# Query weights and attention rows laid at small offsets in SBUF from the operands that they meet on TensorE

## What was changed

The query weights, one tensor for the high halves and one for the low, become four tensors each, one for each query head of a group, with small unused gaps ahead of each pair. The attention rows, with four slots each for the high and the low half, become four tensors each, with gaps of 4, 8, 16 and 28 floats ahead of the pairs. The unused 120 floats behind `vcur` go, the 128 columns of ones move into a part of `eb` that is free at that time, and the place ahead of `nfy` and `woh1` grows by 8 floats. So `sw`, `eb`, `qT` and all that lies behind them move too. The instructions, their order and their waits stay as they were.

```diff
-        ones = sb("ones", [128, 128])
...
         kcur = sb("kcur", [128, 2, 512])
         vcur = sb("vcur", [128, B, DH + 1])
-        sb("vcur_end", [128, 120])
         sw = sb("sw", [128, 2, 512])
         eb = sb("eb", [128, 2, 512])
+        ones = eb[:, 1, 0:128]
         qT = sb("qT", [128, 2, G, 512])
...
-        wqh = sb("wqh", [128, G, KT, 128], f32r)
-        wql = sb("wql", [128, G, KT, 128], f32r)
+        wqh, wql = [], []
+        for g in range(G):
+            sb(f"wq_gap{g}", [128, 16 if g == 0 else 8])
+            wqh.append(sb(f"wqh{g}", [128, KT, 128], f32r))
+            wql.append(sb(f"wql{g}", [128, KT, 128], f32r))
...
-        ath = sb("ath", [128, 4, 512], f32r)
-        atl = sb("atl", [128, 4, 512], f32r)
+        ath, atl = [], []
+        for i, gap in enumerate((4, 8, 16, 28)):
+            sb(f"at_gap{i}", [128, gap])
+            ath.append(sb(f"ath{i}", [128, 512], f32r))
+            atl.append(sb(f"atl{i}", [128, 512], f32r))
...
-        sb("ffn_place", [128, 6144])
+        sb("ffn_place", [128, 6152])
...
-                    nc.tensor.matmul(o, wqh[:, g, k, :], xh[:, k, cs], start=k == 0, stop=False)
+                    nc.tensor.matmul(o, wqh[g][:, k, :], xh[:, k, cs], start=k == 0, stop=False)
...
-                    ah, al = ath[:, slot, g * 128:(g + 1) * 128], atl[:, slot, g * 128:(g + 1) * 128]
+                    ah, al = ath[slot][:, g * 128:(g + 1) * 128], atl[slot][:, g * 128:(g + 1) * 128]
```

More of the change, by code:

```diff
@@ L240, in parts @@
                 return wch[n // 4 - 4][:, k, :], wcl[n // 4 - 4][:, k, :]
-            return wqh[:, k, :, :].rearrange("p k n -> p (k n)"), wql[:, k, :, :].rearrange("p k n -> p (k n)")
+            return wqh[k][:, :, :].rearrange("p k n -> p (k n)"), wql[k][:, :, :].rearrange("p k n -> p (k n)")
         STAGED = 20
@@ L513, in q_unit @@
                 for k in range(KT):
-                    nc.tensor.matmul(o, wqh[:, g, k, :], xh[:, k, cs], start=k == 0, stop=False)
-                    nc.tensor.matmul(o, wqh[:, g, k, :], xl[:, k, cs], start=False, stop=False)
-                    last = nc.tensor.matmul(o, wql[:, g, k, :], xh[:, k, cs], start=False, stop=k == KT - 1)
+                    nc.tensor.matmul(o, wqh[g][:, k, :], xh[:, k, cs], start=k == 0, stop=False)
+                    nc.tensor.matmul(o, wqh[g][:, k, :], xl[:, k, cs], start=False, stop=False)
+                    last = nc.tensor.matmul(o, wql[g][:, k, :], xh[:, k, cs], start=False, stop=k == KT - 1)
                 last.then_inc(proj_done, 1)
@@ L753, in high @@
                 if n < 36:
-                    hi = woh0[:, slot, :] if n < 32 else flat(wqh[:, slot, :, :])
+                    hi = woh0[:, slot, :] if n < 32 else flat(wqh[slot][:, :, :])
                     act.wait_ge(*((vproj_done, 8) if n < 32 else (proj_done, NK + 5 + slot)))
@@ L758, in high @@
                     if n % 8 < 4:
-                        hi = flat(wqh[:, slot, :, :])
+                        hi = flat(wqh[slot][:, :, :])
                         act.wait_ge(proj_done, NK + 8 * kv + 5 + slot)
@@ L841, in head @@
                     wait(act, out_done, j - 3)
-                    nc.scalar.activation(ath[:, j % 4, :], trp[:, :], ACT.Copy).then_inc(at_hi, 1)
+                    nc.scalar.activation(ath[j % 4][:, :], trp[:, :], ACT.Copy).then_inc(at_hi, 1)
                     for c, i in signs[1:]:
@@ L1138, in head @@
                     dve.wait_ge(at_hi, j + 1)
-                    nc.vector.tensor_tensor(atl[:, j % 4, :], trp[:, :], as_f32(ath[:, j % 4, :]),
+                    nc.vector.tensor_tensor(atl[j % 4][:, :], trp[:, :], as_f32(ath[j % 4][:, :]),
                                             ALU.subtract).then_inc(at_lo, 1)
@@ L1216, in weight_low @@
                 if n >= 32 and n % 8 < 4:
-                    hi, lo = flat(wqh[:, slot, :, :]), flat(wql[:, slot, :, :])
+                    hi, lo = flat(wqh[slot][:, :, :]), flat(wql[slot][:, :, :])
                 else:
```

## The computation

```python
def block(x, ctx, mask, Wq, Wk, Wv, Wo, w1, w2, w3):
    n = layernorm(x)
    q, k, v = rope(n @ Wq), rope(ctx @ Wk), ctx @ Wv          # 32, 8 and 8 heads of 128
    logits = 30 * tanh(einsum('btkgd,bTkd->bkgtT', q, k) * 0.0884 / 30)
    w = softmax(where(mask, logits, -1e30))
    x = x + einsum('bkgtT,bTkd->btkgd', w, v) @ Wo
    n = layernorm(x)
    dq1, dq2, dq3 = (nf4_quant_dequant(w) for w in (w1, w2, w3))   # blocks of 64, 16 levels
    return x + (silu(n @ dq1.T) * (n @ dq2.T)) @ dq3.T
```

## Where the time went without the edit

| what | value |
|---|---|
| time, median of 3 | 825.69 us |
| profiled execution, its own time | 827.54 us |
| profiled execution, span | 825.4 us |
| TensorE matmul busy | 794.5 us, 96% |
| VectorE busy | 691.2 us, 84% |
| GpSimd busy | 515.1 us, 62% |
| ScalarE busy | 482.5 us, 58% |
| mean granted TensorE clock | 0.994 |

### Its profile

How to read it: one execution, slowest core, us unless ns; L and a number is a source line. 1 busy time by engine, 2 the same in 40 slices (tenths; PEclk the granted TensorE clock), 3 DMA queues, 4 the chain that set the end, 5 groups by cost and what they waited for, 6 DMA issues and landing times.

```text
span 825.4 us, 10671 instructions
## 1 busy us (share of the span) xinstructions
PE 794.5 (96%) x3806; PEld 638.8 (77%) x3806; DVE 691.2 (84%) x737; ACT 482.5 (58%) x603; POOL 515.1 (62%) x278
## 2 busy tenths in 40 slices
PE   7899998999999999999999999999789999999988
PEld 5677885878878877877877877877577788887876
DVE  4786773789999999999999999999988999996612
ACT  6356743765756665666666666665435676774500
POOL 5665186676998977979969989777312335253010
PEclk9999999999999999999999999999999999999999
DMA  9525646422343533523522523423201310402022
GB/s 329 175 102 166 179 120 193 137 77 79 109 128 90 146 91 90 162 80 85 173 77 77 173 77 112 124 52 96 77 14 52 96 52 26 146 27 74 14 67 102
DMA packets 60980, 87.55 MB, mean 106 GB/s; under 512 B 6272, under 2 KB 29952, under 8 KB 60928
## 3 DMA queue, kind: packets, MB, share of 16 engines
q1 hardware_dynamic: 59744, 84.06, 34.3%
q10 hardware_dynamic: 1184, 2.82, 1.1%
HBM read 51.00 MB, written 19.07 MB: 85 GB/s over the span
## 4 chain that ended last, share of the span: by engine, by line
PE 79%; DVE 7%; issue 6%; POOL 4%; DMA 2%; ACT 1%; POOLq 0%; SPq 0%; DVEq 0%
PE prjs L514 6%; PE prjs L515 6%; PE prjs L516 6%; PE bank L530 6%; PE bank L532 6%; PE bank L531 6%; PE avp L604 6%; PE bank L576 5%; PE bank L496 4%; PE bank L498 4%; PE bank L497 4%; PE trp L503 4%; DVE nfv L952 3%; PE prjs L496 2%; PE prjs L498 2%
## 5 line engine op out<-in xcount | busy, mean ns | idle before, releaser
L820 ACT ACTIVATE eb<-bank 128x512 f32<-128x512 f32 x64 | 38.2, 598 | 162.6 <-PE bank L576 162.5
L1295 POOL TENSOR_TENSOR eb<-eb,maskf 128x512 f32<-128x512 f32 x64 | 110.2, 1722 | 35.3 <-ACT eb L822 34.9
L1230 POOL TENSOR_TENSOR qT<-cs_loop,sw 128x512 f32<-128x512 f32 x57 | 101.1, 1773 | 43.3 <-DMA sw<-cs_loop 38.8
L530 PE MATMUL bank<-woh,ath 128*128 128x512 f32 x256 | 107.0, 418 | 5.8 <-DVE atl L1139 5.8
L514 PE MATMUL prjs<-xh,wqh 128*128 128x512 f32 x256 | 105.5, 412 | 2.6 <-POOL wql L1221 2.6
L532 PE MATMUL bank<-woh,atl 128*128 128x512 f32 x256 | 101.4, 396 | 0.0
L515 PE MATMUL prjs<-xl,wqh 128*128 128x512 f32 x256 | 100.6, 393 | 0.0
L516 PE MATMUL prjs<-xh,wql 128*128 128x512 f32 x256 | 100.5, 393 | 0.0
L531 PE MATMUL bank<-wol,ath 128*128 128x512 f32 x256 | 100.1, 391 | 0.0
L952 DVE SCALAR_TENSOR_TENSOR nfv<-nfq,nfv 128x1408 f32<-128x1408 uint8 x42 | 89.8, 2138 | 0.7
L952 DVE SCALAR_TENSOR_TENSOR nfx<-nfq,nfx 128x1408 f32<-128x1408 uint8 x42 | 82.2, 1958 | 0.1
(11 more groups left out here) (179 smaller groups left out, 2011.1 us busy)
## 6 DMA issues: line engine op xcount, KB each, us to landing
sw<-cs_loop SPq DMA_DIRECT2D x114, 128.0 KB, 2.3
stage<-wq_pieces SPq DMA_DIRECT2D x32, 256.0 KB, 2.9
stage<-wo_pieces SPq DMA_DIRECT2D x32, 256.0 KB, 2.7
stage<-dq_scratch SPq DMA_DIRECT2D x32, 256.0 KB, 3.4
ks_scratch<-qT SPq DMA_DIRECT2D x16, 256.0 KB, 2.0
vs_scratch<-vst SPq DMA_DIRECT2D x16, 256.0 KB, 3.0
kcur<-ks_scratch SPq DMA_DIRECT2D x16, 256.0 KB, 3.0
vcur<-vs_scratch SPq DMA_DIRECT2D x16, 256.0 KB, 3.3
```

The source lines that it names most:

```text
L530: nc.tensor.matmul(o, ah, wh[:, g, :], start=g == 0, stop=False)
L1295: nc.gpsimd.tensor_tensor(part, part, maskf[:, :].rearrange("p (o t) -> p o t", o=1).to_broadcast([128, G, S]), ALU.mult).then_inc(weights ...
```

## Expected

TensorE was taken to bound the loop. Excesses over 389 ns of 4.4 us and 2.3 us made about 6.7 us; a little under half, 2.7 us, recovered gave 823.0 us, range 820.0 to 826.2 us.

## Measured

Slower: a run takes 0.57% more time than it did.

| | kernel before | changed kernel |
|---|---|---|
| time, median of 6 runs each | 825.93 us | 830.35 us |
| lowest and highest | 825.49, 827.52 us | 829.70, 833.38 us |
| ratio | | 1.0057, 95% interval 1.0037 to 1.0078 |
| span of the profiled execution | 825.4 us | 831.3 us |
| mean granted TensorE clock in it | 0.994 | 0.991 |

The change makes the kernel 0.57% slower, 4.7 us by the ratio, with an interval of 3.1 to 6.4 us. The median lies 4.15 us above the upper end of the predicted range.

A forecast was written before the change was run, and what follows sets the result against it.

The forecast's parts named there:

- TensorE sets the pace of the loop: Loop of 64 steps: TensorE's matmul row always busy, so savings or losses pass almost in full until VectorE's 4 to 5% slack.
- the excess of the loop's matmuls over 389 ns: Query and output matmuls against feed-forward matmuls of the same shape at 389 ns: about 6.7 us, the most there is.
- a little under half: Share of the loop's 6.7 us taken as recovered, 2.7 us; the part from other engines' and DMA writes stays.
- the five lines that the 6.7 us were added up from: L515, L516, L532 and L531 give 4.4 us above 389 ns; L530, beyond its first matmul, 2.3 us.
- the first query line's mean of 412 ns: L514, first query line: by the same sum as L530, its mean leaves next to nothing to recover.
- the 470 ns of the output unit: L530's first matmul in each unit; with three at 389 ns its mean would be 409 ns, against 418 ns.
- The way to the other side: Moved qT, eb, sw and query weights cost 768 query matmuls 3 ns each: 2.3 us, 828.0 us; slower by over 0.2%: 0.14.

## Review

### Why the prediction was wrong

**The cause of the measured outcome.** The query weights had lain whole multiples of 512 bytes from the moving operands beside which they are loaded, and that was the best of the six distances that were tried (0, 320, 352, 384, 416 and 480 bytes, modulo 512), not a bad one. There a unit of 12 query matmuls settles after its third matmul to steps of 226.7 to 226.9 ns. At the offsets of the change its mean steps stay at 231 to 235 ns: 47.4 ns more per unit, 3.0 us in 64 units. With one gap of 32 bytes put into the kernel before ahead of the query weights, which moves them and all behind them, a unit takes 62.9 ns more and the kernel 0.45% more (0.28 to 0.62%). Moving every tensor by 32 bytes, with all distances kept, leaves the time at 0.9995 of the kernel before (0.9979 to 1.0012). With the query weights alone put back in the changed kernel, its excess fell from 0.57% to 0.35% (0.21 to 0.48%), and 1.8 of the 3.0 us of query steps came back. The intervals of these two ratios overlap, so the return rests on the steps of one profiled execution of each. The output matmuls with `wol` as the moving operand add 4.5 ns each, 1.1 us (and with the attention rows put back they took 227.9 ns again in place of 231.7), of which the `woh` matmuls give a part back, so that the output unit as a whole loses 12.0 ns, 0.8 us.

**What was right.** The prediction said that TensorE sets the pace of the loop and that whatever a matmul saves or loses goes into the end almost in full. It did: 3.8 us more in the steps of the loop and 4.3 us by which TensorE is behind after it, against 4.7 us measured (3.1 to 6.4). It also said that nothing but the reading of two operands side by side could change. The Trainium skill, "SBUF — State Buffer", section "SBUF: two separate sides", says that among the engines only a port pair shared by VectorE and GpSimd causes contention, and that TensorE never waits on anyone. The runs agree as far as they go: with `sw`, `eb` and `qT` moved, which other engines write and read all through the loop, the sum of a query unit changed by 0.1 ns and that of an output unit by 1.4 ns. Single steps of the query unit changed by up to 3.0 ns; `eb` is also an operand of the matmuls just ahead of the unit, so this may be TensorE's own reading, and was not settled.

**The step that failed.** The prediction read the excess of the loop's matmuls over 389 ns, 6.7 us in sum, as a loss by place of which the new offsets would recover a little under half, 2.7 us. Nothing was recovered, and 3.8 us were lost in the steps. For the query there was next to nothing to recover. The excess of 4 ns in its means was not due to where the weights lay. With the steps unchanged, the kernel that was only shifted shows 391 and 390 ns instead of 393 at a clock of 0.998 instead of 0.994, so 2 to 3 ns were stretches at half clock; the rest sits in the first three matmuls of a unit, 306, 231.5 and 230.4 ns. Over the five lines that the 6.7 us were added up from, the same comparison takes off 2 to 3 ns each, 2.8 us, which no place could give back. A mean over a unit hid that its other matmuls were already at the floor. (The sum also held that the first query line's mean of 412 ns left next to nothing. That comes out with the 480 ns which the first query matmul of a unit takes in the trace, and not with the 470 ns of the output unit.) For the output, the excess of `woh` over `wol` (233 against 227 ns) did have to do with place in part, but not with the offsets that the change chose: 12.0 ns per unit were lost, while with the attention rows put back to distance 0 within the changed kernel a unit took 15.4 ns less than in the kernel before, and the `woh` step 230.9 ns.

**The way to the other side.** The prediction named it, new meetings as bad as the old ones, with 3 ns more on the 768 query matmuls, 2.3 us and 828.0 us. The direction was right and the size was small: it took the excess of the slower `woh` line, whose mean of 396 ns was the worst of those not led by a unit's first matmul, for the new ones. Measured were 4.0 ns on the query (47.4 / 12, 3.0 us) and 4.5 ns on `wol`, a line that this way left out, and that stood lowest before, at 391 ns. Here the query lines lost about 4 ns and `wol` 4.5 ns, while the two `woh` lines, the ones with the most excess, lost none.

The Trainium skill, "SBUF — State Buffer", has a table in the section "A bandwidth-pool intuition that's wrong (but worth ruling out)", which says that TensorE loads weights through a second, independent read port. Taken alone that would make the distance between its two operands irrelevant. The measurement differs: 226.8 ns at distance 0 against steps of 230, 232 and 238 ns at 352 bytes, with the same instructions.

**What stays open.** With the query weights back at distance 0 in the changed kernel, its query units settled later: 230.0 ns at the sixth matmul and 226.7 ns only at the eleventh, where the kernel before has that at the fourth: 18.9 ns more per unit, or 1.2 us. So a distance of 0 alone does not make the short unit. Neither the moved `sw`, `eb` and `qT` nor the order of the pairs does this: each alone, in the kernel before, leaves the sum of the query unit within 0.6 ns. It was not tried whether the attention rows and output weights do, nor what decides how fast a unit settles. Nor was the gap of 32 bytes tried with everything behind the query weights held in place. What speaks for the query weights themselves is that the four heads of the changed kernel, beside the same other work, have means of 229.3 to 233.7 ns by their distance. About 0.9 us between the 3.8 us of the loop's steps and the 4.7 us of the ratio lies within the interval; 0.4 us of it are the 192 value matmuls, whose two operands the change put 256 bytes apart (modulo 512) and whose steps rose by 1 to 3 ns; no run isolates this.

### What to carry to other kernels

Where matmuls run back to back with a new stationary operand each, look at the step within a group, matmul by matmul, before an excess in the mean is blamed on anything: the first few of a group, and the stretches at half clock, can make up all of it. When one tensor is moved by a few bytes or an unused tail is dropped, every tensor behind it moves too; hold the distance between operands that TensorE reads side by side, and test a placement by moving one tensor at a time, with an unused tensor behind it that keeps the others in place. For the query matmuls whole multiples of 512 bytes were the best distance tried, and the others cost 2 to 7 ns in 227. For the output matmuls 256 bytes did as well as whole multiples (229.2 ns against 229.3 to 230.8), and the other six distances averaged 231.7 to 234.1 ns in the changed kernel.

### What the runs showed of the hardware

- The step of back-to-back matmuls goes with the distance between the moving operand and the stationary operand loaded beside it. Means over the second to the eleventh matmul of a unit, in the changed kernel: 229 ns at 256 and 320 bytes, 231.7 ns at 384, and 232 to 234 ns at 32, 160, 224, 352, 416, 448 and 480 bytes. At distance 0 they are 227.6 ns (query) and 230.6 ns (output) in the kernel before. That the two reads slow each other is the inference. Pairs of quite different tensors agree at one distance (231.7 ns for both at 384 bytes), and one distance agrees from kernel to kernel (233.3 ns for output matmuls at 448 bytes in two of them). The agreement is not complete: distance 0 gave 227.3 to 229.5 ns for the query and 229.3 to 230.8 ns for the output, by what else had moved.
- At distance 0 a unit can need some matmuls to settle, and the pattern recurs from place to place: 236, 228, 233, 231 and then 226 to 227 ns was seen in an output unit of the kernel before and in a query unit of the changed kernel with its query weights put back.
- With their own distances kept, output units became faster when they moved by 32 bytes against the tensors ahead of them: 2847.0 ns against 2857.9 ns. When all tensors moved together they did not (2859.6 ns). So their place against something ahead of them matters, and which tensor it is was not isolated.
